# Attention outputs kept transposed: group sums moved from TensorE to DMAs, projection without transposes

**Trace summary.** How to read it: one execution, slowest core, us unless ns; L and a number is a source line. 1 busy time by engine, 2 the same in 40 slices (tenths; PEclk the granted TensorE clock), 3 DMA queues, 4 the chain that set the end, 5 groups by cost and what they waited for, 6 DMA issues and landing times. The chain is left out here.

```text
span 2474.4 us, 56285 instructions
## 1 busy us (share of the span) xinstructions
PE 2231.2 (90%) x16851; PEld 1208.6 (49%) x16852; DVE 1568.0 (63%) x2931; ACT 1368.2 (55%) x2707; POOL 486.4 (20%) x644
## 2 busy tenths in 40 slices
PE   6565999999985999999999999999999999999997
PEld 5224999999971233433434333343343343443335
DVE  6522222222215998897897987988889789788604
ACT  1241111111110377786786776777778677678772
POOL 1372222232224002102022020120220211204000
PEclk9787999999995699998998998999999999999989
DMA  8693111111112001101001011010110110101002
GB/s 314 106 124 66 34 38 34 38 34 38 35 29 64 1 14 34 32 17 28 25 23 35 15 34 28 16 33 21 28 34 15 33 29 20 30 21 34 2 1 68
DMA packets 74412, 100.47 MB, mean 41 GB/s; under 512 B 16266, under 2 KB 54936, under 8 KB 73976
## 3 DMA queue, kind: packets, MB, share of 16 engines
q1 hardware_dynamic: 59880, 71.29, 11.6%
q0 software_dynamic: 10064, 21.94, 3.3%
q10 hardware_dynamic: 4224, 4.19, 0.5%
HBM read 70.70 MB, written 26.15 MB: 39 GB/s over the span
## 5 line engine op out<-in xcount | busy, mean ns | idle before, releaser
L1081 DVE TENSOR_REDUCE mxp<-psM 128x1 f32<-128x512 f32 (+2 forms) x2304 | 1316.4, 636 | 267.0 <-PE psM L1213 153.1
L1152 ACT ACTIVATE probs<-psS 128x512 f32<-128x512 f32 (+1 forms) x2192 | 1133.6, 592 | 326.4 <-PE psS L1233 304.4
L1233 PE MATMUL psS<-qa,ka 50*128 50x512 f16 (+3 forms) x2304 | 700.4, 374 | 45.4 <-ACT probs L1152 35.7
L1213 PE MATMUL psM<-ka,qa 48*128 48x512 f16 (+2 forms) x2304 | 677.8, 381 | 70.0 <-DMA ka<-qk_scratch 35.1
L1255 PE MATMUL psO<-probs,vh 128*32 128x512 f32 (+2 forms) x5056 | 598.6, 554 | 16.5 <-ACT attn L1165 15.6
L1213 PEld LDWEIGHTS psM<-ka,qa 48*128 48x128 f16 x2304 | 178.0, 94 | 589.1 <-DVE mxp L1081 452.8
L1233 PEld LDWEIGHTS psS<-qa,ka 50*128 50x128 f16 x2304 | 186.1, 94 | 208.4 <-ACT probs L1152 184.1
L822 PEld LDWEIGHTS psH<-xgT,w_now 128*128 128x128 f32 x2272 | 266.2, 193 | 3.6
L822 PE MATMUL psH<-xgT,w_now 128*128 128x128 f32 x2272 | 266.4, 276 | 0.0
L759 DVE COPY xgT<-psX 128x256 f32<-128x256 f32 x71 | 30.1, 424 | 351.2 <-PE psX L810 351.2
L1065 POOL COPY vh<-v_all 128x544 f32 x14 | 9.4, 669 | 1101.7 <-PE psO L1255 1101.7
(11 more groups left out here) (145 smaller groups left out, 1363.9 us busy)
## 6 DMA issues: line engine op xcount, KB each, us to landing
w_sb<-w SPq DMA_DIRECT2D x16, 1024.0 KB, 10.0
y_scratch<-wv SPq DMA_DIRECT2D x71, 128.0 KB, 1.7
qa<-qk_scratch SPq DMA_DIRECT2D x116, 64.0 KB
ka<-qk_scratch SPq DMA_DIRECT2D x116, 64.0 KB
w_sb<-x SPq DMA_DIRECT2D x8, 512.0 KB, 4.9
xn_scratch<-w_sb ACTq DMA_DIRECT2D x8, 512.0 KB, 5.2
qk_scratch<-s_st SPq DMA_DIRECT2D x16, 256.0 KB, 11.4
qk_scratch<-work SPq DMA_DIRECT2D x16, 256.0 KB, 10.2
```

What stands on the lines that cost most here:

```text
L1081: dve.tensor_reduce(mxp[:, i, c:c + 1], psM[:, slot, 0:tile_width(tile)], AX, ALU.max).then_inc(m_done, 1)
L1152: act.activation(probs[u % 2][:, m, 0:w], psS[:, n % RING, 0:w], ACT.Exp).then_inc(exp_done, 1)
L1213: ins = pe.matmul(psM[:, slot, 0:w], qa[jg][rows, i * P:(i + 1) * P], ka[jg][rows, c * CH:c * CH + w], start=True, stop=not diagonal, tile ...
L1233: ins = pe.matmul(out_at[:, col:col + w], ka[j][rows, kb * P:(kb + 1) * P], qa[j][rows, (qt + 1) * CH - w:(qt + 1) * CH], start=True, stop ...
```

**Starting point.**

- time, median of 3 runs (lowest to highest): 2463.23 us (2460.97 to 2464.57)
- the profiled execution's own time, its span: 2476.07 us, 2474.4 us
- TensorE busy: 2231.2 us (90%)
- VectorE busy: 1568.0 us (63%)
- ScalarE busy: 1368.2 us (55%)
- GpSimd busy: 486.4 us (20%)
- mean of the DMA traffic: 41 GB/s
- granted TensorE clock, share of full speed: 0.941

**Reference program.**

```python
scores = jnp.einsum('bhqd,bhkd->bhqk', q, k) / jnp.sqrt(jnp.float32(hd))
scores = jnp.where(causal[None, None], scores, mask_value)
attn = jax.nn.softmax(scores, axis=-1)
...
out = jnp.einsum('bhqk,bhkd->bhqd', attn, v)
out = out.transpose(0, 2, 1, 3).reshape(B, S, D)
out = out @ c_proj_w + c_proj_b
...
x = x + _L0_attn_ref(xn, ...) + _L0_ffn_ref(xn, ...)
```

**Change tried.**

`fold`, `turn` and the second copy `o_keep` go. ScalarE copies `psO` to one of two buffers `oT`, and the next query tile's products wait for this copy. SyncE stores the whole 128 x 512 buffer to `o_dram`, still transposed and in four groups. Once a head is stored, GpSimd issues three DMAs, one behind another, that add the rows of groups 1, 2 and 3 to those of group 0 in DRAM. Near the end, the numerators of heads 0 to 14 are loaded as `num` (rows are heads and their columns, columns are tokens) into the space of `v_all`; the denominators are loaded, inverted, stored and loaded again, repeated for the 16 rows of each head, as `rden`. The last head goes through the same in two halves, the second of them (the early tokens) within the output stage. That stage multiplies `num` by `rden` and uses it directly as the stationary operand of the projection; it has four result buffers of two blocks of tokens. SyncE's key and query loads are issued after the store of the same quad, and its loads of the maxima at other places of its order.

```diff
+        o_dram = nc.dram_tensor("o_scratch", [H, P, S], F32, kind="Internal").ap()
...
-                oT = sb("oT", [P, CH], scope=scope)
+                oT = [sb(f"oT{q}", [P, CH], scope=scope) for q in range(2)]
...
+                    def store(h, u):
+
+                        qt = QUADS[u][0]
+                        wait_apart(sp, "sp", o_copied, START + NCH * h + NCH - qt)
+                        sp.dma_start(o_dram[bass.ds(h, 1), :, qt * CH:(qt + 1) * CH].rearrange("h p s -> (h p) s"),
+                                     oT[qt % 2][:]).then_inc(o_stored[qt % 2], 16)
...
+                            if ends_tile(u):
+                                store(h, u)
+                            if qt % 2 == 0 and b == qt and not last:
+
+                                wait_apart(sp, "sp", pv_done, START + NQ * h + u + 1 + CREDIT)
+                                load(h + 2, j, slice(qt * CH, (qt + 2) * CH), loaded[j])
+                            if last and h == H - 1:
+                                outputs_of(u)
...
+                        if u == 10:
+                            sp.wait_ge(v_ready, START + H)
+                            wait_apart(sp, "sp", o_summed, SUMS * (H - 1))
+                            sp.dma_start(den_rows[0:NCH * (H - 1), :], o_dram[0:H - 1, HD, :].rearrange("h (c s) -> h c s", c=NCH)).then_inc(den_loaded, 16)
+                            load_num(sp, num, 0, H - 1, slice(0, S), raw_loaded)
...
+                        if last and h == H - 1:
+                            sum_groups(pool, o_stored, o_summed, h, 2, slice(S // 2, S))
+                        else:
+                            sum_groups(pool, o_stored, o_summed, h, 4, slice(0, S))
...
-                        act.wait_ge(o_turned, START + q)
-                        act.copy(oT[:], psO[:]).then_inc(o_copied, 1)
-
-                    def o_keep(h, u):
-                        qt = QUADS[u][0]
-
-                        act.wait_ge(o_turned, START + NCH * h + NCH - qt)
-                        act.copy(attn[:, 4 * qt:4 * qt + 4, bass.ds(h, 1), :].rearrange("p b h d -> p b (h d)"),
-                                 psO[:, 0:P].rearrange("p (b d) -> p b d", b=4)[:, :, 0:VW]).then_inc(o_kept, 1)
+                        act.wait_ge(o_stored[qt % 2], START + 16 * (NCH // 2 * h + (NCH - 1 - qt) // 2))
+                        act.copy(oT[qt % 2][:], psO[:]).then_inc(o_copied, 1)
...
-                            pe.wait_ge(o_kept, START + NCH * h + NCH - 1 - qt)
+                            pe.wait_ge(o_copied, START + NCH * h + NCH - 1 - qt)
...
-                    def turn(h, u):
-
-                        pe.wait_ge(o_copied, START + NCH * h + NCH - QUADS[u][0])
-                        for b in range(4):
-                            ins = pe.matmul(psO[:, 32 * b:32 * b + 32], oT[:, b * P:(b + 1) * P], con("fold"), start=True, stop=True)
-                        ins.then_inc(o_turned, 1)
...
+        def sum_groups(pool, o_stored, o_summed, h, tiles, cols):
+
+
+            for q in range(2):
+                wait_apart(pool, "pool", o_stored[q], START + 16 * (NCH // 2 * h + tiles))
+            for g in (1, 2, 3):
+                pool.dma_start(o_dram[bass.ds(h, 1), 0:32, cols].rearrange("h p s -> (h p) s"),
+                               o_dram[bass.ds(h, 1), 32 * g:32 * g + 32, cols].rearrange("h p s -> (h p) s"),
+                               accum_op=ALU.add, max_dma_last_dim=8192).then_inc(o_summed, 16)
+                wait_apart(pool, "pool", o_summed, SUMS * h + (SUMS if cols.stop < S else 0) + 16 * g)
...
                 @block.gpsimd
                 def _(pool):
                     start_counts(pool)
+                    sum_groups(pool, o_stored, o_summed, H - 1, 4, slice(0, S // 2))
...
+                    act.wait_ge(begun, START)
+                    wait_apart(act, "act", o_summed, SUMS * (H + 1))
+                    last_den(act, den_last, 1, den_loaded)
+                    load_num(act, num, H - 1, H, slice(0, S // 2), rest_loaded)
+                    act.wait_ge(den_turned, START + 1)
+                    last_rden(act, den_last, 1, rden_stored)
+                    act.wait_ge(rden_stored, START + 16)
+                    load_rden(act, rden, H - 1, H, slice(0, S // 2), rest_loaded)
...
+                        dve.tensor_tensor(num[:, :, cols], num[:, :, cols], rden[:, :, cols], ALU.mult).then_inc(normed, 1)
...
+                                ins = pe.matmul(psP[:, n % 4, b * D:(b + 1) * D], num[:, k, at:at + P], wp[:, k, :],
+                                                start=(k == 0), stop=(k == KD - 1))
```

More of the change, by code:

```diff
@@ L99, in const_layout @@
     for name, width in (("ident", P), ("tri", P), ("mult", 3 * NT), ("eid", E), ("grid", JG),
-                        ("block", NB), ("fold", 32), ("tok", NT), ("scan", TOPK * E * NT)):
+                        ("block", NB), ("tok", NT), ("scan", TOPK * E * NT)):
         at[name] = (cols, width)
@@ L116, in const_array @@
     put("ident", np.eye(P))
-    put("fold", (r[:, None] % 32 == np.arange(32)[None, :]) & (np.arange(32)[None, :] < VW))
     put("tri", r[:, None] < r[None, :])
@@ L176, in build @@
         y_dram = nc.dram_tensor("y_scratch", [NB * P, D], F32, kind="Internal").ap()
+        rden_dram = nc.dram_tensor("rden_scratch", [H, S], F32, kind="Internal").ap()
+        o_dram = nc.dram_tensor("o_scratch", [H, P, S], F32, kind="Internal").ap()
         cst = sb("cst", [P, CW])
@@ L205, in build @@
         expert_of = sb("expert_of", [P, NB], I32)
-        passed = {name: sem(f"passed_{name}") for name in ("sp", "pool", "dve")}
+        passed = {name: sem(f"passed_{name}") for name in ("sp", "pool", "dve", "act")}
         def wait_apart(eng, name, semaphore, value):
@@ L859, in _, with stage_attend @@
                     second(NB - 1, NI, 0)
-        def stage_attend(attn, side):
+        def stage_attend(num, rden, den_last, side, o_stored, o_summed, raw_loaded):
             scope = ExitStack()
@@ L881, in stage_attend @@
                 s_ready, exp_done, pv_done = sem("s_ready"), sem("exp_done"), sem("pv_done")
-                o_copied, o_turned, o_kept = sem("o_copied"), sem("o_turned"), sem("o_kept")
+                o_copied = sem("o_copied")
                 m_ready, m_done, m_chain = sem("m_ready"), sem("m_done"), sem("m_chain")
                 negm_copied, negm_loaded = sem("negm_copied"), sem("negm_loaded")
+                den_loaded, den_turned, rden_stored = sem("den_loaded"), sem("den_turned"), sem("rden_stored")
+                den_rows = sb("den_rows", [NCH * (H - 1), CH], scope=scope)
                 yg = [sb(f"yg{k}", [P, D], scope=scope) for k in range(TOPK)]
@@ L1001, in _ @@
                     negm(0, 0, late=True)
+                    def store(h, u):
[3 more added lines that the diff above has]
+                                     oT[qt % 2][:]).then_inc(o_stored[qt % 2], 16)
                     def step(h, j, i, last=False):
-                        for part in range(4):
-                            if part == 0:
+                        for u in range(NQ):
+                            qt, b = QUADS[u]
+                            if u == TURN_EARLY + 1:
@@ L1006, in step @@
                                 negm(j, 2 * h + 1, late=False)
-                            if part == 2 and not (isinstance(h, int) and h == H - 1):
+                            if u == TURN_LATE + 1 and not (last and h == H - 1):
                                 negm(1 - j, 2 * h + 2, late=True)
[L1009 to L1013, removed]
+                            if ends_tile(u):
+                                store(h, u)
@@ new lines, in step, with outputs_of @@
+                            if qt % 2 == 0 and b == qt and not last:
[3 more added lines that the diff above has]
+                                outputs_of(u)
+                    def outputs_of(u):
+                        if u == 10:
[3 more added lines that the diff above has]
+                            load_num(sp, num, 0, H - 1, slice(0, S), raw_loaded)
+                        if u == 16:
+                            sp.wait_ge(den_turned, START + 1)
+                            sp.dma_start(rden_dram[0:H - 1, :].rearrange("h (c s) -> h c s", c=NCH), den_rows[0:NCH * (H - 1), :]).then_inc(rden_stored, 16)
+                        if u == 19:
+                            sp.wait_ge(rden_stored, START + 16)
+                            load_rden(sp, rden, 0, H - 1, slice(0, S), raw_loaded)
+                        if u == 30:
+                            wait_apart(sp, "sp", o_summed, SUMS * H)
+                            last_den(sp, den_last, 0, den_loaded)
+                            load_num(sp, num, H - 1, H, slice(S // 2, S), raw_loaded)
+                        if u == 33:
+                            sp.wait_ge(den_turned, START + 2)
+                            last_rden(sp, den_last, 0, rden_stored)
+                        if u == 34:
```

(129 more changed lines are left out.)

**Predicted.** TensorE was taken to bound the attention stage (busy 1470 of 1570 us), VectorE close behind at 1325. Sum: 2463 - 100 (attention stage) - 8 (output stage) = 2355 us, between 2315 and 2405.

**Outcome.** Run time went up by 1.6%.

The changed kernel took 2499.9 us (median of four runs, 2494.26 to 2507.97) against 2462.1 us of the kernel before, measured beside it; the ratio is 1.016 with a 95% interval of 1.0125 to 1.0195. It is slower by about 38 us, where 2355 us had been forecast.

A forecast was written before the change was run, and what follows sets the result against it.

The forecast's parts named there:

- TensorE is the bound: Attention stage: TensorE limits the time, busy 1470 of 1570 us, with VectorE close behind at 1325 us.
- dropping its fp32 turns of the finished tiles: Attention stage: about 143 us of TensorE's busy time goes over all 128 turns; 100 us taken as the gain.
- the 1.12 us for a turn: Attention stage: TensorE's busy time per turn, from 138.4 us for 123 turns; about 143 us over all 128.
- VectorE, with equal load: Attention stage: TensorE falls to about 1332 us, level with VectorE's 1325; equally loaded coupled engines wait more for each other.
- The stores of the tiles and the adds in DRAM: Attention stage: a 256 KB store per tile and three adds per head, some 100 us to finish, off the path until the last head.
- the strongest way to the other side: Adding DMAs outlast a head and hold up key, query and last loads: 2500 us; chance of slower overall 0.09.
- a chain of 15 to 25 us of small DMAs: Last head, before the second output half: store, three adds, load, reciprocal, store, load; partly beside the first half's 14 us.
- The output stage goes from 52 to 40 to 45 us: Output stage: projecting alone takes 28 us for 32 blocks, plus the last head's DMA chain; 8 us back.

**Why the prediction was wrong.**

The main cause of the slowdown is an order of DMA issues that the change altered in passing. SyncE loads each head's row maxima in four small DMAs just before TensorE needs them. The changed kernel issues them behind eight key and query loads for a later head, and TensorE waits for them 62.3 us in all at 14 seams (a seam is the piece from the copy of a head's seventh tile to the copy of the next head's first). TensorE's clock stands at the lower level, 1.2 GHz in place of 2.4, for longer there: some 151 us of these seams against 78 us before, estimated from their mean granted clocks. With the old order put back alone the changed kernel took 2438.4 us instead of 2499.9, which is faster than before (ratio 0.986 instead of 1.016); with the new order alone put into the kernel before, that took 2552.3 us against 2473.3.

The second cause is 7.7 MB that are loaded during the last head: the attention numerators of the other heads and the reciprocals of their denominators. That head took 108.0 us against 76.1 before, with 22.7 us of it in a single stall in which ScalarE waited for a store; with most of these bytes left out it took 65.4 us and the kernel 2460.4 us. Not all of that is the bytes: the last head of that run had no stretch at the lower clock, the changed kernel's had one of 45 us, and with the same bytes left out and the maxima first it took 80.5 us.

Point by point:

- *TensorE is the bound, and dropping its fp32 turns of the finished tiles, 143 us of busy time, gives back some 100 us in the attention stage.* The mechanism was right, its size too large. Away from the seams the time of 15 heads fell from 1054.9 to 991.2 us. With the order put back, the stretch from the first tile copy of head 0 to that of head 15 fell from 1481.3 to 1409.9 us, by 71 us. The mis-sized term is the 1.12 us for a turn: that is how long its matmuls are busy, but they overlap with others, and without them TensorE's busy time fell by 0.74 us for each of the 90 tiles away from the seams and the time by 0.71 us. For all 128 tiles that makes 95 us of busy time, not 143.
- *VectorE, with equal load, will take much of the gain.* The equal load came true: away from the seams both engines were busy 936 and 937 of 991 us. But it took little: TensorE's busy time fell by 66.9 us there and the time by 63.7 us, and each tile interval got shorter in every head, by 0.3 to 1.0 us.
- *The stores of the tiles and the adds in DRAM are off the path until the last head.* This step failed. They do finish long before their results are needed, with 5.4 us per add, so the strongest way to the other side that I had named, adds that outlast a head and make the kernel take 2500 us, did not occur; that the measured time is 2499.9 us is a coincidence. But the adds hold up the key loads at the seam. With the adds cut to 128 columns, most of the sums left out, TensorE's wait for keys fell from 32.7 to 1.4 us and the kernel took 2457.5 us.
- *Left out altogether: where SyncE issues the other loads.* I had described the new places and put no price on them. This is the step that turned the sign. That TensorE's matmuls waited for no DMA from head to head in the kernel before should have been read as "these DMAs are just in time", not as "free".
- *The last head's loads of the stage after it were counted as a chain of 15 to 25 us of small DMAs, beside the projections.* The chain was a little longer, 27 us from the last tile copy to the landing of the last reciprocals. But the 7.7 MB of the other heads' numerators and reciprocals were not in the sum at all; the last head took 32 us more than before, 22.7 us of it the stall behind these bytes.
- *The output stage goes from 52 to 40 to 45 us, 8 us back.* Right in direction and nearly in size: from the last tile copy to the end it took 48.4 us instead of 55.1, 6.7 us back, though TensorE idles for 7.5 us between its halves until the chain of adds, loads and a reciprocal has ended.

The sum by pieces of the two profiled executions: 63.7 us gained within heads, 66.6 us lost at seams, 31.9 us lost in the last head, 6.7 us gained at the end, and 2.2 us gained ahead of the first tile copy.

**What to carry to other kernels.**

Where a change moves DMA issues in an engine's program, list for each load when it was issued and when it is first needed, in the trace of before; a load with a few us to spare is on the path as soon as eight issues stand ahead of it, at 0.35 to 0.73 us each here. Put small loads that someone waits for ahead of large ones that nobody needs yet. Bytes that a new design defers to the end must be priced by the rate of their own DMAs, and another queue doesn't get out of their way: with the 7.7 MB loaded through ScalarE's queue instead of SyncE's, a 240 KB store of SyncE took 25.6 us to land, against 22.8 us behind them and 3.0 us with most of them left out. Price a removed group of matmuls by the busy time that the engine has with and without it, as a group's own busy time also holds what overlaps with others: 0.74 us came off for 1.12 us here.

**What the runs showed of the hardware that I had not expected.**

TensorE's clock fell to the lower level, 1.2 GHz, without an idle stretch as well. In the last head of the kernel before, TensorE waits mostly for ScalarE's exps, at most 0.5 us at a time in the 10 us ahead; with TensorE busy 4.05 and 4.59 of 5 us in these steps, the granted clock went to 0.50 (stretch and its length in us; busy us and instructions of TensorE's matmuls, its weight loads, VectorE, ScalarE and GpSimd; granted clock, DMA share, GB/s):

```profile
2365.00:2370.00 5.00, 4.05 (x28) 0.87 (x24) 0.00 (x0) 4.35 (x9) 0.00 (x0) 1.00 0.00 0
2370.00:2375.00 5.00, 4.59 (x46) 1.71 (x38) 0.00 (x0) 3.96 (x9) 0.00 (x0) 1.00 0.00 0
2375.00:2380.00 5.00, 4.46 (x23) 1.65 (x22) 0.00 (x0) 3.91 (x10) 0.00 (x0) 0.80 0.01 3
2380.00:2385.00 5.00, 4.74 (x21) 0.63 (x20) 0.00 (x0) 3.05 (x7) 0.00 (x0) 0.50 0.00 0
```

At the lower clock TensorE is the slower of the two and looks busier: 42.5 of 45 us in the changed kernel's last head, at a clock of 0.51, from 2345 to 2390 us. Stretches at the lower clock came in the last heads of six of the eight profiles here, at another place in each, in some of them after a wait. With most of the numerators and reciprocals left out the last head had none (65.4 us), with the maxima issued first besides it had two (80.5 us). What decides this wasn't tried, nor whether the turns' work had held the clock up there, so how much of the 31.9 us that the changed kernel's last head lost is owed to the clock and how much to the bytes stays open beyond the stall of 22.7 us. A busy TensorE at the lower clock isn't a TensorE with more to do.
